# Pair products of a compressed interaction network on 124 rows instead of 117, and one product step over 128 rows summed in quarters of the array

## The diff under test

Copies 0 to 3 get seven more rows (124), which hold seven features at an offset of 0, 0, 13 and 26, so that six of the seven products make up to seven more pairs each. The pairs that are left, 57 of them, fit in 64 rows; the step for them (`t == 0`) multiplies 128 rows, where rows 0 to 63 hold two of the chunk's four slices and rows 64 to 127 the other two, and both factors come from copy 4. So this step has one pair of slices instead of two, and PE sums it with four matmuls of 64 rows and 64 columns. Copy 4 is loaded with six transfers of 64 rows, the others with four (three of 39 rows and one of 7) instead of three. The loads of the later weights stand behind the first chunk's copies instead of ahead of the first spill, the addition of the swapped weights on DVE moves with them, the parts in which a tile is spilled are 23, 10 and 6 features, and on ACT the relu of the first layer comes a step earlier and the copy of half the final sums leaves the first step for the last of the chunk before.

```diff
-ROWS = THIRDS * F
-PRODUCTS = [(0, 4), (0, 1), (0, 2), (1, 2), (0, 3), (1, 3), (2, 3)]
+TRI = F // 3
+EXTRA = 7
+ROWS = THIRDS * F + EXTRA
+OTHERS = F - EXTRA
+PRODUCTS = [(4, 4), (0, 1), (0, 2), (1, 2), (0, 3), (1, 3), (2, 3)]
...
-PARTS = [slice(0, 19), slice(19, 32), slice(32, F)]
+PARTS = [slice(0, 23), slice(23, 33), slice(33, F)]
...
-ROTATION = [(0, 0, 0), (1, 2, 5), (4, 10, 12), (15, 19, 18)]
...
-ROTATION.append((0, LEFT))
-COPIES = len(ROTATION)
+ROTATION = [(0, 0, 0), (5, 2, 3), (6, 12, 7), (14, 23, 22)]
+EXTRA_FROM = [0, 0, TRI, 2 * TRI]
+LOADS = [THIRDS + 1] * 4 + [6]
+COPIES = 5
...
+HALVES = [(0, 3), (1, 2)]
+RUNS = [(0, 0, 1), (0, 3, 1), (1, 1, 2)]
...
-        PAIRS_A_CHUNK = STEPS * BANKS
+        PAIRS_A_CHUNK = 1 + (STEPS - 1) * BANKS
...
             def load_copies(p, u, k):
...
-                    elif v == 4:
-                        sp.wait_ge(cleared, 3)
-                    else:
+                    elif v < 4:
                         sp.wait_ge(hot_summed, HOT_DONE[chunk])
+                    if v == 4:
+                        for c, q, n in RUNS:
+                            for side in range(2):
+                                row = xt[u, EXTRA:F, k, q * SLICE:(q + n) * SLICE]
+                                apart = row.ap[0][0]
+                                twice = bass.AP(tensor=row.tensor, offset=row.offset,
+                                                ap=[row.ap[0], [side * TRI * apart, 2], row.ap[1]])
+                                at = 2 * side + HALVES[c].index(q)
+                                sp.dma_start(x_copy[v][0][64 * c:64 * c + 64, at * SLICE:(at + n) * SLICE],
+                                             twice).then_inc(copied[v][0], 16)
+                        continue
                     for g, r in enumerate(ROTATION[v]):
-                        sp.dma_start(x_copy[v][k % ahead][g::THIRDS, :],
+                        sp.dma_start(x_copy[v][k % ahead][g:THIRDS * F:THIRDS, :],
                                      xt[u, r:r + F, k, :]).then_inc(copied[v][k % ahead], 16)
+                    first = EXTRA_FROM[v]
+                    sp.dma_start(x_copy[v][k % ahead][THIRDS * F:ROWS, :],
+                                 xt[u, first:first + EXTRA, k, :]).then_inc(copied[v][k % ahead], 16)
...
+                        if first and u == 0 and k == 0:
+                            load_weights()
...
             def hidden_step(k, chunk, t):
...
+                if t == 0:
+                    pe.wait_ge(multiplied, pairs_done(chunk, 0, 0))
+                    at = 2 * ((pairs_done(chunk, 0, 0) - 1) % RING)
+                    for e in range(2):
+                        for c in range(2):
+                            rows = slice(64 * c, 64 * c + 64)
+                            half, bank = HALVES[c][e] // 2, HALVES[c][e] % 2
+                            mm = nc.tensor.matmul(hidden[64 * half:64 * half + 64, k % 2, bank, :],
+                                                  w_pairs[rows, 0, bank * HALF_HID:bank * HALF_HID + HID],
+                                                  blocks[rows, at + e, :], start=True, stop=False)
+                    mm.then_inc(hid_pairs, 1)
+                    return
...
                     for t in range(STEPS):
-                        if k % 2 == 0 and not first:
-                            if t == 0:
-                                fin_half_copy(done)
-                            if t == 5:
-                                relu1(done)
...
+                        if k % 2 == 0 and not first and t == 4:
+                            relu1(done)
+                        if k == 1 and not first and t == LAST:
+                            fin_half_copy(2 * p - 1)
+                        if k == 3 and p < PAIRS - 1 and t == LAST:
+                            fin_half_copy(2 * p)
                         if t in (4, 6):
                             spread_x(k, tile, chunk, t // 2 - 2)
```

More of the change, by code:

```diff
@@ L68 @@
 T2 = 256
-ROTATION = [(0, 0, 0), (1, 2, 5), (4, 10, 12), (15, 19, 18)]
-LEFT, = set(range(1, F // 2 + 1)) - {min((ROTATION[v][g] - ROTATION[u][g]) % F, (ROTATION[u][g] - ROTATION[v][g]) % F)
-                                     for u, v in PRODUCTS if v < 4 for g in range(THIRDS)}
-ROTATION.append((0, LEFT))
-COPIES = len(ROTATION)
+ROTATION = [(0, 0, 0), (5, 2, 3), (6, 12, 7), (14, 23, 22)]
+EXTRA_FROM = [0, 0, TRI, 2 * TRI]
+LOADS = [THIRDS + 1] * 4 + [6]
+COPIES = 5
 AGAIN = max(r for rs in ROTATION for r in rs)
@@ L112, in build @@
         copies = sb("copies", [P, 2 * COPIES - 1, COLS], F32)
-        x_copy = [[copies[0:ROWS, 4 * s + u if u < 4 else 8, :] for s in range(2 if u < 4 else 1)] for u in range(COPIES)]
+        x_copy = [[copies[0:ROWS if u < 4 else P, 4 * s + u if u < 4 else 8, :] for s in range(2 if u < 4 else 1)] for u in range(COPIES)]
         blocks = sb("blocks", [P, 2 * RING, SLICE], F32)
@@ L250, in build @@
         N_GROUPS = len(GROUPS)
-        PAIRS_A_CHUNK = STEPS * BANKS
+        PAIRS_A_CHUNK = 1 + (STEPS - 1) * BANKS
         def pairs_done(chunk, t, bank):
-            return PAIRS_A_CHUNK * chunk + BANKS * t + bank + 1
+            return PAIRS_A_CHUNK * chunk + (BANKS * t + bank if t else 1)
         def gram_places(k, chunk, j):
@@ L271, in loads_done @@
         def loads_done(u, tile, k):
-            return 16 * len(ROTATION[u]) * (tile + 1 if len(x_copy[u]) == 2 else 2 * tile + k + 1)
+            return 16 * LOADS[u] * (tile + 1 if len(x_copy[u]) == 2 else 2 * tile + k + 1)
         @block.sync
@@ L289, in _ @@
             sp.dma_start(ids_tile[1][:, :], ids_t[1]).then_inc(ids_loaded[1], 16)
[L291 to L311, removed]
@@ L312, in _, with load_weights @@
-            sp.dma_start(wt1b[FIN1:FIN1 + DENSE, :],
-                         W_top1[FIN1 + CONV2:FIN1 + CONV2 + DENSE, :]).then_inc(mlp_loaded, 16)
-            sp.dma_start(wt2[:, :, :], W_top2.rearrange("(m p) n -> p m n", p=P)).then_inc(mlp_loaded, 16)
+            def load_weights():
+                sp.wait_ge(zeroed, 4)
+                sp.dma_start(w_fin2[:, 0:FH - 1, :],
+                             W2[0:(FH - 1) * P, :].rearrange("(h p) n -> p h n", p=P)).then_inc(fin_loaded, 16)
+                sp.dma_start(w_fin2[0:HID, FH - 1, :], W2[(FH - 1) * P:F * HID, :]).then_inc(fin_loaded, 16)
+                w1_fin = W1[:, HID:HID + FIN1].rearrange("(i j) k -> j i k", j=F)
+                for c in range(4):
+                    rows = slice(c * SLOT, (c + 1) * SLOT)
+                    top = slice(c * SLOT, c * SLOT + TOP)
+                    n = len(range(c, F, 4))
+                    n_top = len(range(c, TOP, 4))
+                    sp.dma_start(w_fin1[rows, 0:n, :], w1_fin[0:SLOT, c::4, :]).then_inc(fin_loaded, 16)
+                    sp.dma_start(w_fin1[top, F1A:F1A + n_top, :],
+                                 w1_fin[SLOT:F, SLOT + c::4, :]).then_inc(fin_loaded, 16)
+                    sp.dma_start(w_swapped[rows, 0:n_top, :],
+                                 w1_fin[SLOT + c::4, 0:SLOT, :].rearrange("i j k -> j i k")).then_inc(fin_loaded, 16)
+                with nc.allow_non_contiguous_dma(reason="a few hundred words"):
+                    sp.dma_start(wt3[:, :], W_top3.rearrange("(m p) n -> p (m n)", p=P)).then_inc(mlp_loaded, 16)
+                    sp.dma_start(bias1[:, :], b_top1.rearrange("(m p) -> p m", p=P)).then_inc(mlp_loaded, 16)
+                    sp.dma_start(bias2[:, :], b_top2.rearrange("(m p) -> p m", p=P)).then_inc(mlp_loaded, 16)
+                sp.dma_start(wt1a[:, :], W_top1[FIN1:FIN1 + CONV2, :]).then_inc(mlp_loaded, 16)
+                sp.dma_start(wt1b[0:FIN1, :], W_top1[0:FIN1, :]).then_inc(mlp_loaded, 16)
+                sp.dma_start(wt1b[FIN1:FIN1 + DENSE, :],
+                             W_top1[FIN1 + CONV2:FIN1 + CONV2 + DENSE, :]).then_inc(mlp_loaded, 16)
+                sp.dma_start(wt2[:, :, :], W_top2.rearrange("(m p) n -> p m n", p=P)).then_inc(mlp_loaded, 16)
@@ L360, in next_ids, with pair_body @@
                              ).then_inc(ids_loaded[u], 16)
-            def pair_body(p, last_pair):
+            def pair_body(p, first, last_pair):
                 for u in range(2):
@@ L368, in pair_body @@
                         load_copies(p, u, k)
-            pair_body(0, False)
+                        if first and u == 0 and k == 0:
+                            load_weights()
+            pair_body(0, True, False)
             for p in range(1, PAIRS - 1):
-                pair_body(p, False)
-            pair_body(PAIRS - 1, True)
+                pair_body(p, False, False)
+            pair_body(PAIRS - 1, False, True)
             sp.wait_ge(y_ready, 1)
@@ L407, in hidden_step @@
                     for c in range(2):
-                        at = 2 * ((PAIRS_A_CHUNK * k + BANKS * t + bank) % RING) + c
+                        at = 2 * ((pairs_done(chunk, t, bank) - 1) % RING) + c
```

(38 more changed lines are left out.)

## What the kernel has to compute

```python
e = stack([tbl_f[ids[:, f]] for f in range(39)], axis=1)        # 2048 x 39 x 32
conv1 = einsum('bid,bjd,ijk->bkd', e, e, W1.reshape(39, 39, 128))
hidden1, final1 = conv1[:, :64, :], conv1[:, 64:, :]
conv2 = einsum('bid,bjd,ijk->bkd', e, hidden1, W2.reshape(39, 64, 128))
z = sum(concatenate([final1, conv2], axis=1), axis=2)           # 2048 x 192
h = relu(concatenate([z, dense], axis=1) @ W_top1 + b_top1)     # 512
h = relu(h @ W_top2 + b_top2)                                   # 256
y = h @ W_top3                                                  # 1
```

## Baseline

| what | value |
|---|---|
| time, median of 3 | 869.83 us (868.68 to 870.37) |
| profiled execution, its own time | 860.2 us |
| its span | 858.4 us |
| PE, DVE, ACT, POOL busy | 89%, 81%, 67%, 62% |
| SyncE's DMA queue (q1) | 153243 packets, 164.76 MB, 67.0% of 16 engines |
| chain of waits that ended last, by engine | PE 24%, SPq 22%, DMA 19%, DVE 18%, ACT 12% |
| from 300 to 400 us: PE and DVE busy | 94.73 us and 88.14 us |
| from 300 to 400 us: DMA share, granted clock | 0.83, 1.00 |

### One profiled run, no edit

The page is one execution under the profiler, slowest core; times in us unless marked ns, Lnnn a source line. Parts: engine busy times, 40 slices in busy tenths (PEclk is TensorE's granted clock), DMA queues, the critical chain, the costliest instruction groups (busy, mean ns, idle before and its releaser), DMA issues.

```text
span 858.4 us, 17408 instructions
## 1 busy us (share of the span) xinstructions
PE 766.9 (89%) x6518; PEld 456.0 (53%) x6518; DVE 699.2 (81%) x1097; ACT 576.8 (67%) x1573; POOL 532.4 (62%) x535
## 2 busy tenths in 40 slices
PE   2685788889899998999998999999899999999987
PEld 1685122445446463646554554646465646556576
DVE  4965898978789889898987888988899898989820
ACT  0202065778677876777777878787778777778791
POOL 6777777777776767677777757677767676000000
PEclk9897897999999999999999999999999999999978
DMA  5857878787888878888888888888888887878000
GB/s 116 231 126 181 273 201 274 196 245 184 254 224 228 239 203 275 186 256 199 238 184 269 201 261 217 240 230 225 251 215 258 195 264 193 298 188 262 31 1 1
DMA packets 173740, 178.38 MB, mean 208 GB/s; under 512 B 144300, under 2 KB 154490, under 8 KB 156056
## 3 DMA queue, kind: packets, MB, share of 16 engines
q1 hardware_dynamic: 153243, 164.76, 67.0%
q0 software_dynamic: 16992, 8.73, 7.0%
q10 hardware_dynamic: 3420, 3.79, 1.5%
HBM read 161.97 MB, written 15.24 MB: 206 GB/s over the span
## 4 chain that ended last, share of the span: by engine, by line
PE 24%; SPq 22%; DMA 19%; DVE 18%; ACT 12%; issue 5%; DVEq 0%; ACTq 0%
DMA copies<-xt 17%; DVE blocks L743 16%; PE hidden L409 11%; SPq L336 9%; SPq L354 7%; ACT arena L619 6%; PE sums L448 4%; PE sums L431 4%; PE sums L472 3%; ACT xdiag L607 3%; SPq L294 2%; ACT act L640 2%; SPq L289 1%; DVE turned L759 1%; SPq L284 1%
## 5 line engine op out<-in xcount | busy, mean ns | idle before, releaser
L385 POOL DMA_INDIRECT emb<-in_tbl,ids_tile x531 | 532.2, 1002 | 194.7 <-issue 190.7
L743 DVE TENSOR_TENSOR blocks<-copies 117x512 f32<-117x512 f32 x840 | 525.2, 693 | 90.1 <-DMA copies<-xt 45.5
L409 PE MATMUL hidden<-blocks,w_pairs 117*64 117x512 f32 x1792 | 437.6, 611 | 38.8 <-DVE blocks L743 36.0
L619 ACT ACTIVATE arena<-sums 64x480 f32<-64x480 f32 (+2 forms) x938 | 294.6, 314 | 157.7 <-PE sums L431 137.7
L409 PEld LDWEIGHTS hidden<-blocks,w_pairs 117*64 117x64 f32 x1792 | 141.4, 138 | 259.5 <-DVE blocks L743 125.8
L431 PEld LDWEIGHTS sums<-xdiag,turned 64*103 64x103 f32 x2000 | 98.8, 168 | 80.1 <-issue 39.9
L607 ACT ACTIVATE xdiag<-turned 32x468 f32<-32x468 f32 (+1 forms) x256 | 119.0, 465 | 3.5
L431 PE MATMUL sums<-xdiag,turned 64*103 64x78 f32 x2000 | 112.9, 258 | 3.2 <-ACT arena L619 1.8
L578 ACT ACTIVATE hid_high<-hidden 32x512 f32<-32x512 f32 x128 | 75.3, 589 | 25.2 <-PE hidden L409 23.3
L448 PE MATMUL sums<-arena,w_fin 128*128 128x128 f32 x640 | 81.1, 283 | 0.3
L448 PEld LDWEIGHTS sums<-arena,w_fin 128*128 128x128 f32 x640 | 75.7, 196 | 3.2
(11 more groups left out here) (71 smaller groups left out, 291.2 us busy)
## 6 DMA issues: line engine op xcount, KB each, us to landing
copies<-xt SPq DMA_DIRECT2D x448, 312.0 KB
xt<-emb SPq DMA_DIRECT2D x64, 152.0 KB
emb<-in_tbl,ids_tile POOLq DMA_INDIRECT x531
xt<-emb SPq DMA_DIRECT2D x32, 104.0 KB
arena<-in_fold ACTq DMA_DIRECT2D x1, 2688.0 KB
xt<-emb SPq DMA_DIRECT2D x32, 56.0 KB
blocks<-hot_t SPq DMA_DIRECT2D x3, 500.0 KB
turned<-hot_t SPq DMA_DIRECT2D x2, 468.8 KB
```

What stands on the lines that cost most here:

```text
L385: pool.indirect_dma_start(out=emb[u][:, f * D:(f + 1) * D], out_offset=None, in_=tables[f], in_offset=bass.IndirectOffsetOnAxis(ap=ids_til ...
L409: mm = nc.tensor.matmul(hidden[64 * c:64 * c + 64, k % 2, bank, :], w_pairs[0:ROWS, t, bank * HALF_HID:bank * HALF_HID + HID], blocks[0:RO ...
L619: op = nc.scalar.activation(out[:, :, cols].rearrange("p h (u b) -> p h u b", u=2), g[rows, i], ACT.Copy)
L743: op = nc.vector.tensor_tensor(blocks[0:ROWS, at + c, :], a[:, cols], b[:, cols], ALU.mult)
```

## Forecast, written ahead of the run

The prediction took the loop of transfers on SyncE's queue as the only bound: 869.8 us + 20 for a longer loop - 6 at the start - 3 at the tail = 881 us, range 838 to 912.

## On the chip

The edit cost 25.8% of the run time.

The changed kernel takes 1094.92 us (median of 10 runs, 1084.54 to 1100.66) against 869.32 us before (median of 10, 861.88 to 872.62). The ratio is 1.2585, with a 95% interval from 1.2535 to 1.2635: 26% slower. The profiled execution took 1091.33 us with a span of 1089.5 us. Further down, medians are of all runs, while the ratios leave out executions in a state of the chip that is some per cent slower.

A forecast was written before the change was run, and what follows sets the result against it.

The forecast's parts named there:

- the loop of transfers on SyncE's queue: Ids, copies, spills and landing on SyncE's queue: about 46 us a tile becomes 47 to 50, the only bound; counted +20 us.
- a mean share of 0.83: Transfer engines' share before the change, in the steady stretch; the prediction cited it and estimated 25.5 us of copying becoming 29.
- its rival: Cheap 7-row issues and transfer engines at 0.95 keep the loop under 45 us a tile: 840 us; faster had 0.38.
- a transfer costs its bytes: A tile's copies grow from 8.7 MB to 10.0 MB, so an estimated 25.5 us of copying becomes 29 us.
- The step on the spills: Spills on SyncE's queue find less backlog behind slower copy issues (31 to 34 us), so take 12 us instead of 20.7.
- The engines' saving: DVE 2.5 us, PE 0.9 us and relus about 1.1 us less a tile; engines could run one in some 43 us.
- the wait for the relus: PE waits 18.1 us for relus over 16 tiles; earlier relus can give back about 1.1 us a tile.
- The saving of 0.9 us a tile: On PE, four overlapping quarter matmuls replace two pairs of half-array ones of about 0.44 us each.
- the 6 us foretold: At the start, weight loads leave the path ahead of the first spill; of DVE's waits for first copies, 6 us return.
- the 3 us foretold for the end: The kernel's tail was to give 3 us.

## Looking back

### Why the prediction was wrong

The prediction was 881 us in a range of 838 to 912, with 0.57 for slower; the kernel took 1094.92 us. The direction was right, and so was that the loop of transfers on SyncE's queue would be the only bound. The size was not: +226 us instead of +12.

**The main cause is the new transfers on SyncE's queue.** With the changed kernel's products and order kept and only the transfers put back to 39 rows each, the kernel took 870.3 us beside 871.3 us for the kernel before (ratio 1.013, interval 0.984 to 1.043). What else the change costs is at most a few per cent and cannot be told from nothing by these runs.

**What each part of the transfers costs**, by taking them away one after the other: without the 7-row transfers 1094.9 us became 986.7 (108 us); with copy 4's six transfers also put on every second row instead of 64 neighbouring rows, 942.6 (44 us); with copy 4 in one transfer of 128 rows with the same bytes instead of six, 896.2 (46 us); with two transfers of 39 rows for it, 870.3 (26 us). The 986.7 and 942.6 us are single runs on one chip, the last two medians of four on another, where the kernel before ran 7 us shorter, so some 7 of the 46 us can be the chip's. The parts also act on each other: spreading copy 4 brought 79 us while the 7-row transfers were there, and 44 without them.

**The step that failed first: that the transfer engines at a mean share of 0.83 had room.** The prediction took the share as it stood and its rival even hoped for 0.95. From 200 to 700 us the share was 0.84 before and 0.84 after, and between 0.81 and 0.86 in every variant. The packets say why. In the kernel before, there was always something of this queue in flight but for 4.3% of that time. The mean is lower because a transfer of 39 rows runs on 13 of the 16 engines, and the traces fit the same thirteen each time: 13 packets of 8 KB were in flight at once for 43% of the time and more than 14 for 0.3%, while with a transfer of 128 rows among them more than 14 were in flight for 13%.

By an estimate, such an engine had 28 x 3 = 84 packets of 8 KB a tile at 0.409 us, 34.4 us; 464 spill packets of 13 ns, 6.0 us; and its share of the gathers, 7.0% of the time, 3.2 us. That makes 43.6 of the 45.9 us of a tile, 95%. Three engines with no copies pull the mean down.

The Trainium skill ("DMA: Bandwidth & Descriptors", section "Why a DMA increments its semaphore by 16 and not by 1") says that a transfer is spread over the largest number of engines up to 16 that divides its slowest dimension on both sides, and that these are the lowest-numbered ones. By that rule 39 rows take 13 engines and 7 rows take 7, and the packet counts agree for both. That the seven are among the thirteen, as the rule has it, agrees with the traces too: with the 7-row transfers added to the kernel before, more than 14 packets of 8 KB were still in flight for only 0.3% of the time.

**The step that failed next: that a transfer costs its bytes.** The prediction made 29 us of copying a tile out of an estimated 25.5, by bytes, and put the whole loop at 47 to 50 us a tile instead of 46, of which its sum took 1.3 us. No run shows the 25.5 us: packets of the copies were in flight for 37.7 of the 45.9 us of a tile before, and for 52.2 of 60.9 us after. The queue's transfers took 67.0% of 858.4 us before, 575 us of each engine on average, and 71.8% of 1089.5 us after, 782 us: 36% more time for 13% more bytes. Two terms were missing:

- Bytes count on the busiest engines. Added to the kernel before, the eight 7-row transfers a tile cost 62 us, 3.9 us a tile, for 4.5% more bytes. By an estimate from the packets, eight more packets of 0.409 us on the same engines make 3.3 us of that. Where only the bytes on those engines grew (88 packets' worth a tile instead of 84, all of 8 KB, copy 4 in one transfer) the sum gives 4 x 0.41 = 1.6 us a tile, 26 us. The medians lie 26 us apart too (870.3 and 896.2 us), but the four runs of each spread over 15 us, so that the two agree to the microsecond is luck.
- Packets take longer beside such transfers. The mean 8 KB packet took 409 ns before and 492 ns after, though it is the same read and write. With copy 4 in one transfer it took 410 ns; in six transfers of 2 and 4 KB pieces on every second row, 439; on 64 neighbouring rows, 450; with the 7-row transfers as well, 492. The 4 KB pieces themselves went from 195 to 277 ns by being put on neighbouring rows. The Trainium skill ("SBUF — State Buffer", section "Door 1: The DMA port swizzle (why `[64,N]` ≈ `[32,N]`)") says that partitions 0 to 63 reach only 8 of the 16 ports through which transfers write, no more than 0 to 31 do; the faster form on every second row, which is 79 us faster in the changed kernel, agrees with it. By the page's formula rows 117 to 123, where all seven rows land, lie on two ports.

What no run here separates is how much of the 7-row transfers' cost is the seven engines and how much the seven neighbouring rows: a form of 16 rows with the same bytes wasn't tried. In the changed kernel they cost 108 us, 6.8 us a tile, twice the 3.3 us of eight packets on each of the seven engines, and that excess is not explained in parts. Why the 8 KB packets take longer beside the others is argued, not shown: the runs show only that it goes with the rows written and the form of the transfers.

**The step on the spills: 12 us instead of 20.7, since slower issues would leave them less of a backlog.** The opposite happened. The issues of copies took 31.2 us a tile, within the 31 to 34 that were foretold. But the last packet of the copies ended 22.4 us after the last issue, where it was 16.7 before, and the eight spills took 28 and 26 us where they were looked at. The queue issued more slowly than before and still faster than the engines could move. So the loop was 61 us a tile and not 47 to 50.

**What was right.** The engines' saving does not show, as the prediction had it if the loop is the bound: DVE worked 43 us less in all (656.1 against 699.2), as foretold with 2.5 us a tile, and the wait for the relus fell from 18.1 to 2.4 us. The four quarter matmuls overlap, as was hoped. In the run with the old transfers, at a granted clock of 0.96 from 200 to 700 us, PE was busy for 35.7 us in the 32 steps of quarters, 1.1 us each, and a pair of half-array matmuls took 379.3 / 384 = 0.99 us. The saving of 0.9 us a tile was too small, since a pair was put at 0.44 us where the kernel before had 437.6 / 448 = 0.98 us: PE's busy time in these sums went from 437.6 to 379.3 + 35.7 = 415.0 us, 1.4 us a tile. With the old transfers none of this shortened the kernel; DVE's idle time ahead of the products rose by 41 us, which took up its 40 us of less work.

**The start.** The first product came at 78.08 us instead of 86.58, 8.5 us earlier, near the 6 us foretold. (Of the 3 us foretold for the end no run tells anything.) But the loads of the weights now stand ahead of the second chunk's copies, from 75.0 to 97.8 us on the queue, and DVE waits for those copies (12.29 us ahead of the second chunk's first product). The timeline of DVE from 50 to 140 us in the kernel after:

```profile
78.08 1.28 DVE L781 TENSOR_TENSOR blocks<-copies 128x512 f32<-128x512 f32 x2
79.28 2.59 DVE L791 TENSOR_TENSOR blocks<-copies 124x512 f32<-124x512 f32 x4
83.50 12.55 DVE L791 TENSOR_TENSOR blocks<-copies 124x512 f32<-124x512 f32 x20 [1.63 <-DMA copies<-xt]
108.34 1.29 DVE L781 TENSOR_TENSOR blocks<-copies 128x512 f32<-128x512 f32 x2 [12.29 <-DMA copies<-xt]
118.53 2.50 DVE L791 TENSOR_TENSOR blocks<-copies 124x512 f32<-124x512 f32 x4 [8.89 <-issue]
...
137.14 2.46 DVE L757 STREAM_TRANSPOSE turned<-emb 128x1248 f32<-128x1248 f32 x1
```

The second tile is turned at 137.1 us; before it was at 125.7, and with the old transfers in the changed kernel at 122.4. Of the early start 3 us are left with the old transfers, and none with the new ones.

### What to carry to other kernels

Before work is moved from a compute engine to transfers, look at the packets of the trace: how long the queue has none in flight, and how much the busiest transfer engine has to do, packet by packet, and not the mean share. Here transfers of 39 rows used 13 of the 16 engines, and a mean of 0.84 was a full queue. Saving 43 us of VectorE by loading more, in more and smaller transfers, cost 226 us. The transfers of seven neighbouring rows cost far more than their bytes, and so did those of 64 neighbouring rows in small pieces; the large packets beside them took longer (492 ns instead of 409). One transfer of 128 rows with the same bytes in place of six gave some 40 us back.

### What was not expected of the hardware

- Seven rows of 8 KB, eight times a tile, which nothing read, added 62 us to a kernel whose queue had packets in flight all the time from 200 to 700 us but for 4.3%.
- Which rows a transfer writes changed the time by 79 us with the same packets and bytes (1094.9 to 1016.0 us).
- The duration of an 8 KB packet is no constant: 409 to 492 ns on average, by what else is in flight.
- TensorE's granted clock was 1.00 from 200 to 700 us before and 0.86 after, where PE's busy time had fallen from 472 to 391 of 500 us in waiting for products. The 0.86 is a mean over stretches at the clock's two levels, 2.4 and 1.2 GHz. The matmuls of the products' sums took longer too (611 to 714 ns each); PE makes 11% of the chain of waits, so this costs little.
